# Wide input rows, the first tile's sum on TensorE, and one down group of it in plain float32

**Trace summary.** How to read it: one execution, slowest core, us unless ns; L and a number is a source line. 1 busy time by engine, 2 the same in 40 slices (tenths; PEclk the granted TensorE clock), 3 DMA queues, 4 the chain that set the end, 5 groups by cost and what they waited for, 6 DMA issues and landing times.

```text
span 94.0 us, 1396 instructions; the slowest of 8 cores (92.9 to 94.0 us)
## 1 busy us (share of the span) xinstructions
PE 85.6 (91%) x447; PEld 67.3 (72%) x447; DVE 70.7 (75%) x172; ACT 57.3 (61%) x119; POOL 13.1 (14%) x32
## 2 busy tenths in 40 slices
PE   5969994969999799999999999999996999999960
PEld 5968993949996346499964566998453579987830
DVE  5457998977989998797999769689856964646230
ACT  5137995999698994544789586368983322252000
POOL 4020044652030005202200020020002000200000
PEclk9999999999999999999999999999999999999999
DMA  0949999999900790000020000002000002000003
GB/s 2 257 109 334 276 324 284 326 373 299 186 18 3 204 334 20 0 7 0 31 80 0 0 0 0 0 0 112 7 0 0 3 0 112 0 0 0 0 0 112
DMA packets 3192, 8.96 MB, mean 95 GB/s; under 512 B 407, under 2 KB 818, under 8 KB 3186
## 3 DMA queue, kind: packets, MB, share of 16 engines
q1 hardware_dynamic: 2978, 8.09, 26.9%
q0 software_dynamic: 208, 0.80, 4.2%
HBM read 7.04 MB, written 1.05 MB: 86 GB/s over the span
## 4 chain that ended last, share of the span: by engine, by line
PE 61%; DMA 12%; DVE 10%; ACT 8%; SPq 3%; issue 1%; DVEq 0%; ACTq 0%
PE up_ps L362 22%; DMA wd_raw<-w_down 12%; PE down_ps L301 7%; PE down_ps L318 7%; PE down_ps L308 7%; PE hT_ps L335 4%; ACT wd_hi L523 3%; DVE wd_lo L783 3%; DVE nd L701 3%; PE up_ps L384 2%; PE up_ps L378 2%; PE up_ps L375 2%; PE front_ps L246 2%; PE down_ps L283 2%; PE down_ps L271 2%; ACT wd_lo L527 2%
## 5 line engine op out<-in xcount | busy, mean ns | idle before, releaser
L362 PE MATMUL up_ps<-wu_raw,h_all 128*128 128x512 f32 x54 | 25.5, 596 | 0.7 <-ACT h_all L509 0.7
L362 PEld LDWEIGHTS up_ps<-wu_raw,h_all 128*128 128x128 f32 x54 | 9.5, 190 | 7.9 <-issue 6.7
L496 ACT ACTIVATE act_h<-down_ps 128x384 f32<-128x384 f32 x12 | 5.9, 492 | 10.8 <-DVE lg L760 7.6
L318 PE MATMUL down_ps<-wd_lo,n_hi 128*128 128x384 f32 (+1 forms) x48 | 11.4, 345 | 0.0
L301 PE MATMUL down_ps<-wd_hi,n_hi 128*128 128x384 f32 (+1 forms) x48 | 10.8, 349 | 0.0
L308 PE MATMUL down_ps<-wd_hi,n_lo 128*128 128x384 f32 (+1 forms) x48 | 10.4, 338 | 0.0
L701 DVE TENSOR_TENSOR_SCAN nd<-decay_row,nd 128x516 f32<-128x516 f32 x8 | 9.8, 1225 | 0.6 <-ACT nd L466 0.4
L301 PEld LDWEIGHTS down_ps<-wd_hi,n_hi 128*128 128x128 f32 x48 | 8.6, 188 | 1.6 <-issue 1.5
L241 PE MATMUL up_ps<-sm 128*128 128x128 f32 x78 | 9.0, 275 | 0.0
L241 PEld LDWEIGHTS up_ps<-sm 128*128 128x128 f32 x78 | 8.9, 192 | 0.0
L308 PEld LDWEIGHTS down_ps<-wd_hi,n_lo 128*128 128x128 f32 x48 | 8.6, 188 | 0.0
(11 more groups left out here) (102 smaller groups left out, 145.1 us busy)
## 6 DMA issues: line engine op xcount, KB each, us to landing
wu_raw<-w_up SPq DMA_DIRECT2D x3, 768.0 KB, 14.2
wd_raw<-w_down SPq DMA_DIRECT2D x2, 768.0 KB, 12.7
xs<-x SPq DMA_DIRECT2D x4, 256.0 KB, 6.1
cv<-ctx SPq DMA_DIRECT2D x4, 256.0 KB, 6.3
wd_raw<-w_down SPq DMA_DIRECT2D x1, 784.0 KB, 8.3
wd_lo<-wd_raw POOLq DMA_DIRECT2D x1, 768.0 KB, 8.1
out<-xs SPq DMA_DIRECT2D x3, 256.0 KB, 2.0
out<-xs SPq DMA_DIRECT2D x2, 128.0 KB, 1.8
```

The costliest lines, as they stand in the source:

```text
L318: nc.tensor.matmul(acc, n_hi[:, c, :], wd_at(wd_lo, g, c), start=False, stop=False)
L362: mm = nc.tensor.matmul(up_ps[:, :], h_all[:, i, :], wu_raw[:, i, :], start=(i == 0), stop=(i == NH - 1))
L496: nc.scalar.activation(act_h[:, g, :, :].rearrange("p i b -> p (i b)"), down_ps[:, g, at:at + GROUP_H], ACT.Gelu).then_inc(gelu_done, 1)
```

**Old kernel.**

| | before |
|---|---|
| median of 3 runs | 95.56 us |
| profiled execution, own time | 95.94 us |
| its span | 94.0 us (cores 92.9 to 94.0) |
| TensorE products (PE) busy | 85.6 us, 91% |
| VectorE (DVE) busy | 70.7 us, 75% |
| ScalarE (ACT) busy | 57.3 us, 61% |
| GpSimd (POOL) busy | 13.1 us, 14% |
| granted TensorE clock | 0.994 to 1.0 on all cores |

**Reference program.**

```python
# x, ctx: (16, 256, 512); per core 2 sequences = 4 tiles of 128 rows
x = x + tanh(g_xattn) * wkv(time_decay, time_first, k=layernorm(x), v=ctx)   # scan along the 256 rows
n = layernorm(x)
logits = n @ gate_w.T                       # 8 experts, top 2, softmax shares
h = gelu(n @ wd.T + bd) * combine           # 512 -> 8 x 128, and one shared expert
x = x + tanh(g_ffn) * (h @ wu + combine @ bu + gelu(n @ ws_d.T + bs_d) @ ws_u.T + bs_u)
```

**Patch.** The inputs x, ctx and the small constants are laid side by side in one row of each partition: tile 0's x is one transfer, the constants with tile 0's ctx the next, and x with ctx of each later tile one. The gates are worked out by GpSimd from exp(2g), so that ScalarE starts with the table of ln and exp and loads no other before the first GELU. Tile 0's x + gate * y is summed in PSUM by TensorE (x by the identity, y by the identity times the gate), and its statistics and second norm are taken from there in halves; ScalarE copies the sum to x's place later. The low rests of group 1 come by a negated copy and an accumulating DMA, as group 2's do, and tile 0's own products for group 1 are four plain float32 ones on raw weights and a raw copy of n. nm1 of tiles 1 to 3 and the weighing of tile 1's ctx move from VectorE to GpSimd; measure1(2) and merge1(2) move behind scan(1, 0).

```diff
@@ sync: order of loads
-            load_x(0)
-            sp.dma_start(sm[:, :], smalls).then_inc(small_in, 16)
-            load_ctx(0)
-            load_x(1)
-            load_ctx(1)
+            sp.dma_start(xs(0), rows[:, 0:C]).then_inc(x0_in, 16)
+            at = slice(AT_SMALL, AT_CTX[0] + C)
+            sp.dma_start(row[:, at], rows[:, at]).then_inc(small_in, 16)
+            load_rows(1)
+            load_down(0)
             sp.dma_start(bd_raw[:, :], bias_down).then_inc(bd_in, 16)
-            load_down(0)
-            load_x(2)
             load_down(2)
             load_down(1)
+            load_rows(2)
@@ tensor
+            def place_x0():
+                pe.wait_ge(x0_in, 16)
+                for h in range(2):
+                    nc.tensor.matmul(x1_half(h), ident, xs(0, h * C // 2, (h + 1) * C // 2), start=True, stop=False)
+            def add_y0(h):
+                pe.wait_ge(identg_done, 1)
+                pe.wait_ge(y_done, h + 1)
+                for i in range(2):
+                    last = nc.tensor.matmul(hT_ps[:, h, i * P:(i + 1) * P], nd[:, 0, 2 * h + i, 0, 0:P], identg[:, :],
+                                            start=False, stop=(i == 1))
+                last.then_inc(yT_done, 1)
+            def down_plain(g):
+                acc = down_ps[:, g, 0:GROUP[g]]
+                pe.wait_ge(wd_in[g], 16)
+                pe.wait_ge(n_lo_done, 2)
+                pe.wait_ge(n_raw_done, 2)
+                for c in range(NC):
+                    nc.tensor.matmul(acc, n_raw[:, c, :], wd_at(wd_raw, g, c), start=(c == 0), stop=False)
+                add_bias(g)
...
             transpose_first()
-            keep_warm(26)
-            transpose_y(0)
-            keep_warm(13)
-            transpose_normed(0)
+            place_x0()
+            keep_warm(20)
             transpose_front(1)
+            add_y0(0)
+            add_y0(1)
+            keep_warm(7)
+            transpose_normed0(0)
+            transpose_normed0(1)
             down_high(0, 0)
-            down_high(0, 1)
+            down_rest(0, 0)
             down_low(0, 0)
-            down_low(0, 1)
+            down_plain(1)
             down_high(0, 2)
+            down_rest(0, 2)
             down_low(0, 2)
@@ scalar
+            def keep_n():
+                act.wait_ge(n_lo_done, 2)
+                for h in range(2):
+                    nc.scalar.activation(n_raw[:, 2 * h:2 * h + 2, :].rearrange("p c n -> p (c n)"), normT_half(h),
+                                         ACT.Copy).then_inc(n_raw_done, 1)
+            def keep_x1():
+                act.wait_ge(yT_done, 2)
+                for h in range(2):
+                    nc.scalar.activation(xs(0, h * C // 2, (h + 1) * C // 2), x1_half(h),
+                                         ACT.Copy).then_inc(x1_act_done, 1)
...
-            nc.scalar.preload_act_table_set(EXP_TANH)
+            nc.scalar.preload_act_table_set(LN_EXP)
...
             decay_rows(1)
-            nc.scalar.activation(th2[:, :], sm[:, O_GX:O_GX + 2], ACT.Tanh).then_inc(tanh_done, 1)
-            nc.scalar.preload_act_table_set(LN_EXP)
-            act.wait_ge(tanh_done, 1)
-            for k, f in enumerate((-1.0, 0.5)):
-                nc.scalar.activation(tg[:, k:k + 1], th2[:, k:k + 1], ACT.Copy, scale=f).then_inc(tg_done, 1)
+            exp_k(1)
+            down_high(0, 0)
             reciprocals(0, 0)
+            act.wait_ge(tg_step, 4)
+            nc.scalar.activation(identg[:, :], ident, ACT.Copy, scale=tg[:, 0:1]).then_inc(identg_done, 1)
             act.wait_ge(bd_in, 16)
             nc.scalar.activation(bd_hi[:, :], bd_raw[:, :], ACT.Copy).then_inc(bd_hi_done, 1)
-            down_high(0, 0)
             reciprocals(0, 1)
+            down_negate(2, 0)
+            down_negate(2, 1)
             down_high(0, 1)
             down_high(2, 0)
-            down_negate(2, 0)
+            down_negate(1, 0)
+            norm_hi(0)
             down_high(2, 1)
-            down_negate(2, 1)
-            exp_k(1)
-            down_high(1, 0)
-            down_high(1, 1)
-            norm_hi(0)
+            keep_n()
+            keep_x1()
+            down_negate(1, 1)
             nc.scalar.preload_act_table_set(GELU_TANH)
...
             h_out(0, 2)
+            down_high(1, 0)
+            down_high(1, 1)
             scan_copy(2, 0)
@@ vector
             measure1(1)
+            merge1(1)
             scan(0, 0)
...
             quotient(0, 1)
-            merge1(1)
-            residual(0)
             stats2(0)
-            shift1(1)
-            measure1(2)
+            down_low(0, 1)
             norm(0)
-            weigh_ctx(1)
-            merge1(2)
-            down_low(0, 1)
+            down_low(0, 2)
             norm_lo(0)
-            down_low(0, 2)
             down_low(0, 3)
-            for c in range(NC):
-                down_low(1, c)
             routing(0)
             shares(0)
             scale(0, 0)
             carry(1)
             scan(1, 0)
+            measure1(2)
+            merge1(2)
             present(1, 0)
-            shift1(2)
@@ gpsimd
             rstd1(0)
+            gates()
+            rstd1(1)
+            shift1(1)
...
+            Q.tensor_tensor(cv(1), cv(1), pk[:, 1, :], ALU.mult).then_inc(pv_pool_done, 1)
             pool.wait_ge(bd_zero, 1)
             place_bias(0, bd_hi, bd_hi_done)
             place_bias(1, bd_lo, bd_lo_done)
+            add_raw(2, 2)
+            rstd2(0)
             pool.wait_ge(wd_hi_done[0], 1)
...
+            add_raw(1, 4)
```

More of the change, by code:

```diff
@@ L32, with build @@
 O_IOTA = O_GX + 2
-N_SMALL = O_IOTA + NE
-def build(nc, x, ctx, smalls, bias_up, bias_down, w_down, w_up, out):
+N_SMALL = 160
+AT_X = [0] + [C + N_SMALL + C + 2 * C * (t - 1) for t in range(1, NT)]
+AT_SMALL = C
+AT_CTX = [C + N_SMALL] + [AT_X[t] + C for t in range(1, NT)]
+ROW = C + N_SMALL + C + 2 * C * (NT - 1)
+def build(nc, rows, bias_up, bias_down, w_down, w_up, out):
     F32, F32R, U32 = mybir.dt.float32, mybir.dt.float32r, mybir.dt.uint32
@@ L39, in build @@
     ALU = mybir.AluOpType
-    EXP_TANH, LN_EXP, GELU_TANH = "exp_and_others", "natural_log_exp_and_others", "gelu_and_others"
-    x_d = x.rearrange("(t p) c -> t p c", p=P)
-    ctx_d = ctx.rearrange("(t p) c -> t p c", p=P)
+    LN_EXP, GELU_TANH = "natural_log_exp_and_others", "gelu_and_others"
     out_d = out.rearrange("(t p) c -> t p c", p=P)
@@ L69, in build @@
         pm = sb("pm", [P, P], F32R)
-        sm = sb("sm", [P, N_SMALL])
-        xs = sb("xs", [P, NT, C])
+        row = sb("row", [P, ROW])
         pk = sb("pk", [P, NT, C])
-        cv = sb("cv", [P, NT, C])
+        identg = sb("identg", [P, P])
         nd = sb("nd", [P, 2, NC, 2, SLOT])
@@ L108, in build, with xs, cv, x1_half @@
         up_ps = ps("up_ps", [P, C])
+        sm = row[:, AT_SMALL:AT_SMALL + N_SMALL]
         ident = sm[:, O_ID:O_ID + P]
         iota = sm[:, O_IOTA:O_IOTA + NE]
+        def xs(t, a=0, b=C):
+            return row[:, AT_X[t] + a:AT_X[t] + b]
+        def cv(t, a=0, b=C):
+            return row[:, AT_CTX[t] + a:AT_CTX[t] + b]
+        def x1_half(h):
+            return hT_ps[:, h, 0:C // 2]
+        def normT_half(h):
+            return down_ps[:, NG - 1 - h, 0:C // 2]
         def wd_at(w, g, c):
@@ L153, in low_to @@
             return NG * (t - SPLIT_UP) + g + 1
-        small_in, bu_in, bd_in = sem("small_in"), sem("bu_in"), sem("bd_in")
-        x_in = [sem(f"x_in{t}") for t in range(NT)]
-        ctx_in = [sem(f"ctx_in{t}") for t in range(NT)]
+        x0_in, small_in, bu_in, bd_in = sem("x0_in"), sem("small_in"), sem("bu_in"), sem("bd_in")
+        rows_in = [sem(f"rows_in{t}") for t in range(1, NT)]
         wd_in = [sem(f"wd_in{g}") for g in range(NG)]
@@ L161, in build @@
         wd_hi_done, wd_lo_done = [sem(f"wd_hi_done{g}") for g in range(NG)], sem("wd_lo_done")
-        wd_lo_pool_done, wd_neg_done, wd_sum_done = sem("wd_lo_pool_done"), sem("wd_neg_done"), sem("wd_sum_done")
+        wd_lo_pool_done, wd_neg_done = sem("wd_lo_pool_done"), sem("wd_neg_done")
+        wd_sum_done = [sem(f"wd_sum_done{g}") for g in range(NG)]
         wu_hi_done, wu_lo_done = sem("wu_hi_done"), sem("wu_lo_done")
@@ L194, in _, with load_rows @@
         def _(sp):
[L195 to L199, removed]
+            def load_rows(t):
+                at = slice(AT_X[t], AT_X[t] + 2 * C)
+                sp.dma_start(row[:, at], rows[:, at]).then_inc(rows_in[t - 1], 16)
             def load_down(g):
@@ L272, in transpose_y, with transpose_normed0 @@
                 last.then_inc(yT_done, 1)
+            def transpose_normed0(h):
+                pe.wait_ge(norm_done, h + 1)
+                for i in range(2):
+                    c = 2 * h + i
+                    last = nc.tensor.transpose(down_ps[:, NG - 1 - h, i * P:(i + 1) * P], normed[:, c * P:(c + 1) * P],
+                                               ident)
+                last.then_inc(normT_done, 1)
```

(65 more changed lines are left out.)

120 lines of the change are left out of this document (69 added, 51 removed).

**After the run.** New time over old: 1.052, so slower.

The changed kernel takes 100.38 us (median of 4 runs, 99.99 to 100.93) against 95.46 us: ratio 1.052, 95% interval 1.046 to 1.058. It is slower by 4.9 us, outside the range of 93.4 to 96.2 us. In some executions of either kernel the cores of one or both dies show a lower granted clock and take some per cent longer; all ratios and intervals here are of the other executions alone, the medians of the experiments of all. The profiled execution took 99.99 us (95.94 before), its span is 97.8 us (94.0 before), on cores from 96.3 to 97.8 us.

The account below looks back on a forecast made before the run. TensorE was taken to bound the kernel from about 32.5 us: 1.1 us gained at the first scaling, less 0.6 us for tile 2's statistics, about 0.5 us, plus a little from wide rows, gave 94.8 us, range 93.4 to 96.2.

Parts of the forecast that it names:

- That TensorE sets the time from about 32.5 us on: From about 32.5 us TensorE's work stays the same; the change is worth what it moves the third group's transposes, about 0.5 us.
- That n_hi starts near 19.3 us, 1.8 us earlier: Tile 0's front: without VectorE's sum (0.75 us) and ScalarE's group 1 split (1.57), n_hi starts near 19.3 instead of 21.1 us.
- That ScalarE's queue from n_hi to the GELU costs more: Before the first GELU: added copies replace a table load, tanh and group 1's high copies; GELU at 24.9 instead of 25.45 us.
- That the first scaling follows the GELU by 0.95 us instead of 1.54: VectorE after the first GELU: routing, behind four fewer weight splits, is done by then; scaling at 25.85 against 26.99 us.
- That tile 2's statistics, now inside tile 1's scan, cost 0.6 us: VectorE between scan and present: measure1(2) (0.69 us) and merge (about 0.35) added, some 0.4 us absorbed; 0.6 us lost.
- That wide rows bring a little more: Input transfers: they run steadier in wide rows, for a little more gain, with no size given.
- That the plain float32 group shortens TensorE's work: Tile 0's down products for group 1: plain float32 shortens TensorE's work too, with no size given.
- The strongest other side, 96.6 us: Tile 1's whole row needed before the scan, accumulating DMA issued ahead of rstd2: 1.5 us added to the front; slower-by-over-1% chance 0.18.

**Why the prediction was wrong.**

Predicted were 94.8 us with a range of 93.4 to 96.2; measured were 100.38 against 95.46.

The main cause: in tile 0's front the change ties VectorE, ScalarE and TensorE to GpSimd's short queue, and TensorE, idle behind it, loses its clock; behind that ScalarE's queue is 1.8 us longer. Three points mark the way: y, the quotient that is added, times its gate, to tile 0's x; n_hi, the high part of the second norm, taken of that sum, which the first down products need; and the transposes of the third group of h, from which TensorE sets the time. The second half of y is done at 18.21 us instead of 15.75, n_hi starts at 23.30 instead of 21.11, the first GELU at 29.46 instead of 25.45, and the chain passes to TensorE at 37.15 instead of 32.53 us. Each piece was moved by a run: with the weighing of tile 1's ctx back on VectorE, beside the transposes behind the norm, the ratio fell from 1.051 (transposes alone) to 1.034; with exp and statistics of tile 1 later too, to 1.025; with 34 instead of 20 products on the identity alone, from 1.052 to 1.040; with ScalarE's queue 1.3 us shorter alone, to 1.041; with these orders together, 1.022, 97.88 us.

- **That TensorE sets the time from about 32.5 us on, so only what reaches the transposes of h's third group counts.** Right: these started 4.6 us late and the span is 3.8 us longer.
- **That n_hi starts near 19.3 us, 1.8 us earlier.** This is the step that failed, by 4 us: n_hi started at 23.30 us. I subtracted the work that leaves VectorE and ScalarE and took every other operation at the length it had before. The sum with x did leave VectorE, but from the second half of y to n_hi it still took 5.09 us, 5.36 before, and y itself came 2.46 us later: the scan began 1.0 us later, behind statistics that waited for tile 1's wide row, and the first reciprocal another 0.76 us, behind an exp that waited for GpSimd. GpSimd's power for tile 1 took 1.52 us beside the scan and 0.56 without it; the second quotient's first step took 1.52 us beside GpSimd's weighing, and 0.41 when that was taken away. And the sum on TensorE stood behind tile 1's transposes, which waited for the weighing until 17.06 us, 1.2 us past the first half of y.
- **TensorE's clock, which the prediction put at nothing.** 40 instructions on the identity ended at 13.3 us; TensorE was idle for 3.7 us, the granted clock went to 0.50 (1.2 GHz) from 17 to 18.5 us and 0.54 until 20, and transposes and sums took 3.3 us instead of about 2. The Trainium skill, TensorE: Matmul & The Clock Gate, Part 1, says that the clock follows how busy the array has lately been; the traces agree, with TensorE idle in front of each fall that was read. Moving only tile 1's transposes behind the norm left TensorE idle a second time and gained nothing (100.59 us). With 14 more products on the identity and nothing else the kernel took 99.65 us.
- **That ScalarE's queue from n_hi to the GELU costs more.** Right in kind, 0.56 us short: 5.6 us were forecast, 6.16 measured, 4.34 before. With 1.28 us moved out of it the kernel took 99.69 us.
- **That the first scaling follows the GELU by 0.95 us instead of 1.54.** Mostly wrong: it was 1.36 us, so 0.18 us came of the 0.59; the shares were made in time, but VectorE stood idle for 0.50 us between them and the scaling.
- **That tile 2's statistics, now inside tile 1's scan, cost 0.6 us.** Near: from the first scaling to the third group's transposes it took 6.33 us, 5.54 before, so 0.79. With the item above, the way from the GELU to those transposes became 0.61 us longer, where the forecast had it nearly unchanged.
- **That wide rows bring a little more.** The last 0.3 us of the forecast stand on transfers that run steadier, and no run shows that. The constants came later: ScalarE's first work on them began at 4.5 to 6.5 us, 3.6 to 4.9 before, and tile 0's scan at 9.3 to 9.9 us, 8.1 to 9.0 before.
- **That the plain float32 group shortens TensorE's work.** Wrong: it takes 2.58 us against 2.10 for the twelve float32r products. I read the count of instructions as that of products; a plain product is two. The Trainium skill, FP8 and Floating Point Precision, TensorE Precision Notes, gives four passes for true FP32; the times agree with that if a float32r product is one pass, 0.645 us for a plain product of 384 columns and 0.175 for a float32r one.
- **The strongest other side, 96.6 us**, named the wide row ahead of the scan and the accumulating DMA ahead of tile 0's power. The first was there (scan at 9.87 instead of 8.87 us on the slowest cores); in the changed kernel the second was hidden, since the norm came later still: the DMA was issued by 19.2 us, tile 0's power began at 21.4. The range left no room for two engines slowing each other.

What stays open: 2.2% with all orders back. The trace of that run shows 0.5 us for the plain group and three costs of my own edits: tile 1's statistics between the halves of tile 0's scan (1.1 us), tile 2's ahead of n_lo (0.9 us) and a negated copy ahead of tile 1's reciprocals (0.7 us). What each of them is worth in the kernel's time was not measured, so whether the parts of the change cost by themselves is not shown. Putting the orders still nearer to those of before ended at 99.47 us, on cores that lost the clock in one place or another (96.5 to 97.2 us of span, 94.5 to 95.5 us on those that kept it), and so settles nothing. With the wide transfers cut into the old pieces the kernel took 98.05 against 97.88 us, so their width doesn't explain it. Whether the new layout in memory makes tile 0's data late was not tried, and it is the strongest rival left: in both of these runs the three cores on which tile 0's scan began latest are the three slowest, by up to 1.8 and 1.3 us over the fastest core.

**What to carry to other kernels.**

Before work is given to an engine that looks idle, ask who runs at that moment on VectorE with both inputs in SBUF, and which in-order queue will stand behind the result: here GpSimd was busy for 14% of the span before, and one product of 0.69 us given to it cost 1.7 points of the kernel's time, part of it perhaps by the clock. When data comes later, re-count the filler work that holds TensorE's clock, in both directions: too little and the clock falls, too much and the real work stands behind it, most of all once the clock has fallen, when 14 fillers took 3.19 us instead of 1.73. And in a profile count products, not instructions, before one precision is exchanged for another.

**What the runs showed of the hardware.**

- GpSimd and VectorE hold each other up on products whose inputs lie in SBUF: 0.42 us became 1.52 beside a GpSimd product of 1.27 us, 0.69 became 1.57 beside one of 1.32, and GpSimd's one-column power went from 0.56 to 1.52 us beside the scan of 1.23. VectorE's step of the second norm, which reads PSUM, took 0.54 us a half beside a GpSimd product of 1.00 us, and 0.54 without one. The Trainium skill, SBUF — State Buffer, section SBUF: two separate sides, describes a shared pair of ports held for a whole instruction, and names a VectorE instruction with two SBUF inputs beside a GpSimd one that reads SBUF; the lengths agree roughly: the long one ended 0.29, 0.55 and 0.35 us after the other, where its own length alone was 0.42, 0.69 and 0.56.
- The clock is lost core by core: with the orders nearest to the kernel before, two cores fell to 0.50 from 9 to 11 us after 1.7 to 1.9 us without work, two others between 21 and 26 us, and four never; the fallen ones had spans longer by 1 to 2.7 us. In the changed kernel's profile all eight fell (means 0.980 to 0.983); in its three other executions one or two cores each kept 1.0, with spans of 96.0 to 96.5 us, the others 97.0 to 98.8. With 14 more products on the identity none fell below a mean of 0.993 in the profile.
- Where the clock falls matters: two cores of the changed kernel's profile fell early, at 7 to 11 us, with the constants at 6.4 and 6.5 us. Their products on the identity thus ran until 15.6 us instead of 13.3, and the clock was full again when the transposes and sums came. They had the shortest spans, 96.3 and 96.4 us, against 97.8 on the slowest core.
